# A six-block decoder on one core: the turned context kept in DRAM by the first pass, a block-diagonal D product, and two steps moved in the last block

## The chip, the core and the metric

One core of a Trainium2 chip runs the whole kernel. The metric is the device time of one execution in microseconds (us), as a median over runs. The core has TensorE (PE, matrix products; PEld is its weight load), VectorE (DVE), ScalarE (ACT), GpSimd (POOL) and SyncE (SP), which here only issues DMAs.

## The reference, cut to what matters

The input `x` has 16 sequences of 256 tokens and 256 features, the context `ctx_1024` has the same shape, and all is float32. Six blocks follow one another; each adds its result to `x`:

```python
x = x + L0_attn(layernorm(x))            # RWKV-like recurrence, gate, FFN
x = x + L0_xattn(layernorm(x), ctx)      # 16 heads of 64
x = x + L0_ffn(layernorm(x))             # fake-quantised
x = x + L1_attn(layernorm(x))            # scan with 16 states, below
x = x + L1_xattn(layernorm(x), ctx)      # one head, below
x = x + L1_ffn(layernorm(x))             # int8 weights

# L1_attn
delta = mean(softplus(x @ W_delta.T + b_delta), -1)
dA, dBx = exp(delta * -exp(A_log)), delta * (x @ B.T)
h[t] = dA[t] * h[t-1] + dBx[t];  y = h @ C.T + D * x      # D: one factor per feature

# L1_xattn
q = query @ W.T + b
out = softmax(q @ ctx.T, -1) @ ctx
```

## The kernel before

The kernel has two passes over the 16 sequences. The first, `pass_a`, computes the first two blocks and writes two scratch tensors to DRAM; `pass_bc` computes the quantised FFN up to its hidden tensor, and then, in its last part (tiles named `d_...` in the profile), the down projection and the last three blocks.

Both passes are software pipelines written out by hand. A round k works on up to five sequences at different stages, each engine has its own program for a round, and all waits are semaphores. The first five and the last four rounds are unrolled and the eleven between are a hardware loop. In the last part the stages of round k are a = k (down projection, first norm), b = k-1 (scan block), c = k-2 (second norm, query, scores), e = k-3 (weighting of the context) and d = k-4 (int8 FFN, output). It has 20 rounds, k = 0 to 19; b is there for k = 1 to 16, and e for k = 3 to 18.

PE's round in the last part has this order, by the use of its PSUM bank: `z(b)` (the delta product from `y1T`), `pT(e)` (turn the softmax numerators `ex`), `cxT(c)` (turn the context, four 128x128 transposes), `pv(e)`, `yqT(d)`, `y2T(c)`, `bx(b)` (the B product from `y1T`), `skip_product(b)` (the D term, into bank `yo`), `out(d)`, `mean_step(b)`, `down(a)`, `q(c)`, `s(c)` (scores, from `qT` and `cxT`), `state_out(b)` (into `yo`), `y1T(a)` (turn the first norm's result).

ACT's round copies these banks out. Its order is: `round_hidden(a)` (`d_hr`), `za` (absolute value of z), copy of `pT`, `zr`, exponential and logarithm of `za`, copy of `yqT`, copy of `cxT`, `decay(b)` (`d_dA` and `d_dlt`), copy of `y2T`, `query_bias(c)` (`d_qT`), the two exponentials `d_ex` of the scores, and last the copy of `y1T`, for which the next round's `z` waits.

DVE's round goes quantise(d), second_norm(c), quantise_hidden(a), attended(e), last_out(d), scan(b) (whose first instruction `d_dbx` frees the bank of `bx`), down(a), first_norm(a), score_max(c), recurrent(b) (`d_x<-d_R,d_res`, which reads `yo`).

The eight PSUM banks go round over a list of uses (`Shared`). The use number i has bank i modulo 8, and PE waits in `claim` until the use before it on this bank was read. Before the change `q` shares its bank with `pv`, and `bx` shares its own with none.

The D term is computed with a diagonal matrix held in two chunks of 128 rows by 256 columns, of which half the columns of each chunk are zero. A float32 matmul of the source is two instructions in the profile; a transpose is one.

In `pass_a`, SP's queue is in order. It loads the factors of the recurrence for eight groups u of each sequence (`spread_v`, 512 KB each, into four `state` buffers): the load of group u waits until DVE has read group u-4 of the same ring (`rS_done`). The context is turned there as well, for the keys and values of the first cross attention, into the tile `cxT`, which stays in use until the next round.

Of the kernel before, what the change touches and what calls it, by code (L numbers as in the profile page):

```python
# [198 lines left out]
def pass_a(nc, w, x_d, ctx_d, x2_d, y2_d, v_d, amax_col):  # L199
# [39 lines left out]
    with ExitStack() as ctx:  # L239
# [86 lines left out]
        v_out, out_done = flag("v_out", 32), flag("out_done", 32)  # L326
        vb_in = [flag(f"vb_in{n}", 32) for n in range(4)]
# [35 lines left out]
        def _(sp):  # L363
# [39 lines left out]

            def store(e):
                sp.wait_ge(*Dn.emptied("x2", e))
                sp.dma_start(rows_of(x2_d, e), x2[:]).then_inc(out_done.sem, 16)
                sp.wait_ge(*y2_done.at(e))
                sp.dma_start(rows_of(y2_d, e), y2[:]).then_inc(out_done.sem, 16)

            def body(f, s, a, b, e):  # L410
# [5 lines left out]
                if s is not None:  # L416
                    spread_v(s, 3)
                    spread_v(s, 4)
                    spread_v(s, 5)
                    spread_v(s, 6)  # L420
# [24 lines left out]
            sp.wait_ge(*out_done.at(B - 1))  # L445

# [79 lines left out]
        def _(act):  # L526
# [128 lines left out]
            def body(f, s, a, b, e):  # L655
# [47 lines left out]
                if a is not None:  # L703
                    evacuate("oT", a, oT[:])
                    evacuate("cxT", a, cxT[:])
# [788 lines left out]
def pass_bc(nc, w, ctx_d, x2_d, y2_d, y2_max, out_d):  # L1494
# [11 lines left out]
    with ExitStack() as ctx:  # L1506
# [345 lines left out]
        with ExitStack() as ctx2:  # L1852
# [8 lines left out]
            cx, cxT, cxe = sb2("cx", [P, TT, D]), sb2("cxT", [P, C, T]), sb2("cxe", [P, TT, D])  # L1861
# [15 lines left out]
                       [("z", B_), ("pT", E_), ("cxT", C_), ("pv", E_), ("yqT", D_), ("y2T", C_), ("bx", B_),  # L1877
# [34 lines left out]
            def _(sp):  # L1912
                def body(a, b, c, e, d):
# [4 lines left out]
                    if c is not None:  # L1918
                        if later(c):
                            sp.wait_ge(*R.filled("cxT", c - 1))  # L1920
                        sp.dma_start(cx[:], rows_of(ctx_d, c)).then_inc(cx_in.sem, 16)
# [4 lines left out]
                    if b is not None:  # L1926
                        if later(b):
                            sp.wait_ge(*R.emptied("yo", b - 1))
                        sp.wait_ge(*x3_done.at(b))
                        sp.dma_start(res[:], x3[:]).then_inc(x3_kept.sem, 16)  # L1930
                    if c is not None:
                        if later(c):
                            sp.wait_ge(*R.emptied("pv", c - 1))
                        sp.wait_ge(*R.emptied("yo", c))
                        sp.dma_start(x4e[:], x4[:]).then_inc(x4e_in.sem, 16)
# [34 lines left out]
            def _(act):  # L1970
# [35 lines left out]
                def body(a, b, c, e, d):  # L2006
# [16 lines left out]
                    if c is not None:  # L2023
                        evacuate("cxT", c, cxT)
                    if b is not None:
                        decay(b)
                    if c is not None:
                        evacuate("y2T", c, y2T)
                        query_bias(c)
                        act.wait_ge(*max_done.at(c))  # L2030
# [7 lines left out]
                    if a is not None:  # L2038
                        evacuate("y1T", a, y1T)
# [143 lines left out]
            def _(pe):  # L2183
# [46 lines left out]
                def skip_product(b):  # L2230
                    claim("yo", b)
                    for t in range(TT):
                        for kc in range(C):
                            pe.matmul(R.tile("yo")[:, t * D:(t + 1) * D], lhsT=y1T[:, kc, t * P:(t + 1) * P],  # L2234
                                      rhs=ddiag[:, kc, :], start=t == 0 and kc == 0, stop=False)
# [8 lines left out]
                def body(a, b, c, e, d):  # L2244
# [6 lines left out]
                    if c is not None:  # L2251
                        pe.wait_ge(*cx_in.at(c))
                        turn("cxT", c, cx)
# [10 lines left out]
                    if b is not None:  # L2264
                        small("bx", b, lambda kc: bT[:, kc, :], y1T)
# [10 lines left out]
                    if c is not None:  # L2276
# [3 lines left out]
                        pe.wait_ge(*R.emptied("cxT", c))  # L2280
# [10 lines left out]
def build(nc, w, out):  # L2291
# [3 lines left out]
    y2_d = nc.dram_tensor("y2_scratch", (B, T, D), F32).ap()  # L2295
    v_d = nc.dram_tensor("v_scratch", (B, D, T), F32).ap()
    with nc.sbuf_tensor("y2_max", [P, 1], F32) as y2_max:
        pass_a(nc, w, x_d, ctx_d, x2_d, y2_d, v_d, y2_max)
        pass_bc(nc, w, ctx_d, x2_d, y2_d, y2_max, out)
# [21 lines left out]
```

## Time and profile before

| | |
|---|---|
| median of 3 runs | 2080.75 us (2078.48 to 2081.98) |
| profiled execution, its own time | 2075.49 us |
| its span, first to last instruction | 2073.7 us |
| PE busy | 1814.2 us (87%) |
| DVE busy | 1543.3 us (74%) |
| ACT busy | 1180.3 us (57%) |
| `pass_a`, start of the span to about | 1590 us, rounds of 90.2 us |
| last part of `pass_bc`, from 1699.7 us to the end | 374 us, rounds of 20.5 us |

The profile is one execution. "Busy" is the time in which an engine had an instruction in it; PE's instructions overlap, so a row's duration for x8 instructions is a little longer than the step to the next row, and prices of PE work are read as differences of start times. In a timeline row, the bracket tells how long the engine was idle before it and what released it.

### The profile page before, as it was taken

What the parts mean: (1) busy time and instruction counts of PE and PEld (TensorE: products, weight loads), DVE (VectorE), ACT (ScalarE), POOL (GpSimd) and SP (SyncE); (2) the same over time, 40 slices, a digit from 0 to 9 for tenths busy, and PEclk for the clock granted to TensorE, in tenths of its full rate; (3) what the DMA queues carried; (4) which work ended last, traced back from release to release, by engine and by line L of the source; (5) the groups of instructions that cost most, each with busy time, mean ns of one, the idle gap of its engine ahead of it and who ended that gap; (6) DMA issues with size and microseconds to landing.
All of it is one profiled execution on the core that took longest, in us unless ns stands there. A gap on an engine that the chain in (4) does not pass through costs nothing. (4 is left out here: it accounts for less than half of the span.)

```text
span 2073.7 us, 32876 instructions
## 1 busy us (share of the span) xinstructions
PE 1814.2 (87%) x10236; PEld 1292.8 (62%) x10236; DVE 1543.3 (74%) x3079; ACT 1180.3 (57%) x2873; POOL 386.3 (19%) x276
## 2 busy tenths in 40 slices
PE   3478999999999999999999999999974758888985
PEld 2256777777777777777777777776752225555653
DVE  3989787787978778787878878774325784777775
ACT  1125666666666666656656666666772435555552
POOL 1123122121312212131221213112000000222222
PEclk8679999999999999999999999999996778999998
DMA  7422213222121222212132221210002111212221
GB/s 221 103 72 67 71 48 82 63 70 79 52 76 49 80 67 64 79 51 76 51 84 65 67 72 51 74 44 21 6 16 76 55 35 46 82 67 85 71 76 46
DMA packets 80706, 137.77 MB, mean 66 GB/s; under 512 B 6044, under 2 KB 57096, under 8 KB 80392
## 3 DMA queue, kind: packets, MB, share of 16 engines
q1 hardware_dynamic: 79208, 135.86, 22.9%
q10 hardware_dynamic: 1440, 1.18, 0.2%
q8 instruction: 31, 0.51, 0.1%
q14 instruction: 27, 0.22, 0.0%
HBM read 107.66 MB, written 16.78 MB: 60 GB/s over the span
## 5 line engine op out<-in xcount | busy, mean ns | idle before, releaser
L866 DVE TENSOR_TENSOR_SCAN a_state<-a_dT,a_state 128x256 f32<-128x256 f32 x512 | 352.3, 750 | 7.3 <-ACT a_dT L584 0.3
L466 POOL TENSOR_TENSOR a_rstd<-a_var,a_mhalf 128x2 f32<-128x2 f32 x80 | 111.1, 1388 | 852.7 <-DVE a_var L931 423.3
L628 ACT ACTIVATE a_ex<-a_S,a_nmax 128x256 f32<-128x256 f32 x512 | 238.1, 476 | 50.4 <-DVE a_nmax L942 48.7
L647 ACT ACTIVATE a_exT<-a_X 128x512 f32<-128x512 f32 x256 | 153.1, 598 | 185.7 <-PE a_X L1300 184.2
L942 DVE TENSOR_REDUCE a_nmax<-a_S 128x2 f32<-128x512 f32 x256 | 162.6, 676 | 117.9 <-PE a_S L1286 117.9
L637 ACT ACTIVATE a_ex<-a_ex,a_erec 128x256 f32<-128x256 f32 x512 | 217.1, 500 | 7.6 <-DVE a_erec L947 7.6
L858 DVE TENSOR_TENSOR a_state<-a_state,a_kT 128x1024 f32<-128x1024 f32 x128 | 162.9, 1273 | 13.1 <-DMA a_state<-v_scratch 13.1
L1315 PE MATMUL a_V<-a_exT,a_xv 128*64 128x256 f32 x1024 | 141.4, 397 | 34.2 <-ACT a_exT L647 34.2
L1300 PE MATMUL a_X<-a_ident,a_ex 128*128 128x128 f32 x1024 | 157.4, 277 | 11.9 <-ACT a_exT L647 8.8
L877 DVE TENSOR_TENSOR a_rS<-a_state,a_rT 128x1020 f32<-128x1020 f32 x128 | 155.7, 1216 | 8.3 <-PE a_O L1214 3.4
L1300 PEld LDWEIGHTS a_X<-a_ident,a_ex 128*128 128x128 f32 x1024 | 123.8, 141 | 50.5 <-issue 19.2
L1286 PE MATMUL a_S<-a_xkT,a_xqT 64*128 64x256 f32 x1024 | 148.5, 409 | 0.0
L947 DVE RECIPROCAL a_erec<-a_esum 128x4 f32<-128x4 f32 x128 | 22.4, 175 | 146.6 <-ACT a_ex L628 145.0
L1148 PE MATMUL a_D<-a_cxT,a_wkv 128*128 128x256 f32 x512 | 127.6, 393 | 1.0 <-ACT a_cxT L541 0.7
L1148 PE MATMUL a_D<-a_hzT,a_wq 128*128 128x256 f32 x512 | 124.9, 387 | 0.0
L1157 PE MATMUL a_D<-a_wkv,a_cxT 128*128 128x256 f32 x512 | 123.7, 385 | 0.0
L1148 PE MATMUL a_D<-a_hzT,a_w 128*128 128x256 f32 x512 | 122.7, 389 | 0.9 <-ACT a_hzT L608 0.9
L1315 PEld LDWEIGHTS a_V<-a_exT,a_xv 128*64 128x64 f32 x1024 | 63.7, 137 | 95.0 <-ACT a_exT L647 49.1
L1286 PEld LDWEIGHTS a_S<-a_xkT,a_xqT 64*128 64x128 f32 x1024 | 90.1, 190 | 47.8 <-issue 38.2
L1326 PE MATMUL a_D<-a_wout,a_xoT 128*128 128x256 f32 x512 | 118.8, 386 | 0.0
L1262 PE MATMUL a_D<-a_w,a_gT 128*128 128x256 f32 x512 | 117.3, 382 | 0.0
L488 POOL TENSOR_TENSOR a_orstd<-a_ovar,a_mhalf 128x32 f32<-128x32 f32 x16 | 100.8, 6298 | 57.6 <-DVE a_ovar L884 57.6
(293 smaller groups left out, 3485.1 us busy)
## 6 DMA issues: line engine op xcount, KB each, us to landing
a_state<-v_scratch SPq DMA_DIRECT2D x128, 512.0 KB
a_x<-in_x SPq DMA_DIRECT2D x16, 256.0 KB, 12.0
v_scratch<-a_vT SPq DMA_DIRECT2D x32, 128.0 KB
a_xm<-in_x SPq DMA_DIRECT2D x16, 256.0 KB, 2.7
a_cx<-in_ctx SPq DMA_DIRECT2D x16, 256.0 KB, 2.9
a_xr<-a_xw SPq DMA_DIRECT2D x16, 256.0 KB, 2.5
x_scratch<-a_x SPq DMA_DIRECT2D x16, 256.0 KB, 6.0
y_scratch<-a_y SPq DMA_DIRECT2D x16, 256.0 KB, 2.2
```

The lines of the kernel that those rows point to most:

```text
L628: ins = act.activation(ex[n % 4][:, t, :], s_bank[i][:, t * T:(t + 1) * T], ACT.Exp, bias=nmax[:, n, t:t + 1], accum_out=esum[:, n, t:t + 1])
L637: ins = act.activation(ex[n % 4][:, t, :], ex[n % 4][:, t, :], ACT.Copy, scale=erec[:, n, t:t + 1])
L647: act.activation(exT[i][:], x_bank[:], ACT.Copy).then_inc(x_free.sem, 1)
L858: dve.tensor_tensor(state[u % 4][:], state[u % 4][:], kT[:, u // NJ, :].unsqueeze(1).to_broadcast([P, NG, T]), ALU.mult).then_inc(kv_done. ...
L866: ins = dve.tensor_tensor_scan(state[u % 4][:, k, :], dT[:, u // NJ, :], state[u % 4][:, k, :], 0.0, ALU.mult, ALU.add)
L877: dve.tensor_tensor(rS[u % 2][:, :, 1:T], state[u % 4][:, :, 0:T - 1], rT[:, u // NJ, 1:T].unsqueeze(1).to_broadcast([P, NG, T - 1]), ALU.mult
L942: dve.tensor_reduce(nmax[:, 2 * p + i, :], s_bank[i][:].rearrange("p (t k) -> p t k", t=TT), AX, ALU.max, negate=True).then_inc(nmax_done. ...
L1148: ins = pe.matmul(Dn.tile(use)[:, k * T:(k + 1) * T], lhsT=weight[:, kc, (first + k) * P:(first + k + 1) * P], rhs=act_cols[:, kc, :], sta ...
L1157: ins = pe.matmul(Dn.tile(use)[:, t * D:(t + 1) * D], lhsT=act_cols[:, kc, t * P:(t + 1) * P], rhs=weight[:, kc, first:first + D], start=k ...
L1286: ins = pe.matmul(s_bank[i][:, t * T:(t + 1) * T], lhsT=xqT[half, p, t * P:(t + 1) * P], rhs=xkT[half, p, :], start=True, stop=True)
L1300: ins = pe.transpose(x_bank[:, c * T + t * P:c * T + (t + 1) * P], ex[n % 4][:, t, c * P:(c + 1) * P], ident[:])
L1315: ins = pe.matmul(p_bank[i * DH:(i + 1) * DH, (p % 2) * T:(p % 2 + 1) * T], lhsT=xv[:, kc, n * DH:(n + 1) * DH], rhs=exT[i][:, kc, :], sta ...
```

## The change

The first pass also stores its turned context `cxT` to a DRAM scratch tensor `ct_scratch`, and the last part loads that instead of loading and turning the context itself. On SP in `pass_a` the store is issued between the loads of group 5 and group 6, and waits until ACT has written `cxT`. ACT waits for the store of the sequence before, ahead of writing `cxT`. In the last part the turning on PE and the copy on ACT go. The load goes into `cxT` itself and stands behind the copy of `res` in SP's queue. It waits until the scores of the sequence before have read the tile. The product `bx` is moved to the place where the context was turned. The D product uses only the 128 columns of each chunk that are not zero. On ACT the copy of `y1T` is moved from behind the exponentials of the scores to ahead of the wait for their maximum. The list of bank uses has one entry less, so that `q` now shares its bank with `bx`, `s` with `pv`, and `dd` with `z`.

```diff
@@ pass_a, SP
+            def store_context(a):
+                sp.wait_ge(*Dn.emptied("cxT", a))
+                sp.dma_start(rows_of(ct_d, a), cxT[:]).then_inc(ct_out.sem, 16)
@@
                     spread_v(s, 5)
+                if a is not None:
+                    store_context(a)
+                if s is not None:
                     spread_v(s, 6)
@@
             sp.wait_ge(*out_done.at(B - 1))
+            sp.wait_ge(*ct_out.at(B - 1))
@@ pass_a, ACT
                     evacuate("oT", a, oT[:])
+                    if later(a):
+                        act.wait_ge(*ct_out.at(a - 1))
                     evacuate("cxT", a, cxT[:])
@@ pass_bc, last part: banks
-                       [("z", B_), ("pT", E_), ("cxT", C_), ("pv", E_), ("yqT", D_), ("y2T", C_), ("bx", B_),
+                       [("z", B_), ("pT", E_), ("bx", B_), ("pv", E_), ("yqT", D_), ("y2T", C_),
                         ("yo", B_), ("out", D_), ("dd", B_), ("down", A_), ("q", C_), ("s", C_), ("y1T", A_)], B, 4)
@@ SP
-                    if c is not None:
-                        if later(c):
-                            sp.wait_ge(*R.filled("cxT", c - 1))
-                        sp.dma_start(cx[:], rows_of(ctx_d, c)).then_inc(cx_in.sem, 16)
@@
                         sp.dma_start(res[:], x3[:]).then_inc(x3_kept.sem, 16)
+                    if c is not None:
+                        if later(c):
+                            sp.wait_ge(*R.filled("s", c - 1))
+                        sp.dma_start(cxT[:], rows_of(ct_d, c)).then_inc(cx_in.sem, 16)
@@ ACT
-                    if c is not None:
-                        evacuate("cxT", c, cxT)
                     if b is not None:
                         decay(b)
                     if c is not None:
                         evacuate("y2T", c, y2T)
                         query_bias(c)
+                    if a is not None:
+                        evacuate("y1T", a, y1T)
+                    if c is not None:
                         act.wait_ge(*max_done.at(c))
@@
                         ins.then_inc(R.free_sem("s"), 1)
-                    if a is not None:
-                        evacuate("y1T", a, y1T)
@@ PE
-                            pe.matmul(R.tile("yo")[:, t * D:(t + 1) * D], lhsT=y1T[:, kc, t * P:(t + 1) * P],
-                                      rhs=ddiag[:, kc, :], start=t == 0 and kc == 0, stop=False)
+                            pe.matmul(R.tile("yo")[:, t * D + kc * P:t * D + (kc + 1) * P],
+                                      lhsT=y1T[:, kc, t * P:(t + 1) * P], rhs=ddiag[:, kc, kc * P:(kc + 1) * P],
+                                      start=t == 0 and kc == 0, stop=False)
@@
-                    if c is not None:
-                        pe.wait_ge(*cx_in.at(c))
-                        turn("cxT", c, cx)
+                    if b is not None:
+                        small("bx", b, lambda kc: bT[:, kc, :], y1T)
@@
                     if b is not None:
-                        small("bx", b, lambda kc: bT[:, kc, :], y1T)
                         skip_product(b)
@@
-                        pe.wait_ge(*R.emptied("cxT", c))
+                        pe.wait_ge(*cx_in.at(c))
                         to_rows("s", c, qT, cxT, [P] * C)
```

## Rows read from the trace of the kernel before

**Rows 1.** The page: busy tenths of PE and its granted clock, 40 slices.
```profile
PE   3478999999999999999999999999974758888985
...
PEclk8679999999999999999999999999996778999998
```

**Rows 2.** Timeline of PE over one loop round of the last part.
```profile
1873.36 1.99 PE L2201 MATMUL d_R<-d_y1T,c_wdeltaT 128*128 128x256 f32 x8 [0.77 <-ACT d_y1T L1976]
...
1875.62 0.60 PE L2193 MATMUL d_R<-c_ident,d_cx 128*128 128x128 f32 x4
1877.02 1.99 PE L2210 MATMUL d_R<-d_cxe,d_pT 128*128 128x256 f32 x8 [0.80 <-ACT d_pT L1976]
...
1879.61 1.04 PE L2218 MATMUL d_R<-d_y1T,c_bT 128*16 128x256 f32 x4
1880.58 1.99 PE L2234 MATMUL d_R<-c_ddiag,d_y1T 128*128 128x256 f32 x8
1882.41 0.60 PE L2210 MATMUL d_R<-c_wqT,d_yqT 128*128 128x256 bf16 x4
...
1886.49 1.99 PE L2201 MATMUL d_R<-d_y2T,c_wxT 128*128 128x256 f32 x8
1889.49 1.99 PE L2210 MATMUL d_R<-d_cxT,d_qT 128*128 128x256 f32 x8 [1.00 <-ACT d_qT L1995]
...
1892.47 0.66 PE L2193 MATMUL d_R<-c_ident,d_y 128*128 128x128 f32 x4
1893.89 1.99 PE L2201 MATMUL d_R<-d_y1T,c_wdeltaT 128*128 128x256 f32 x8 [0.77 <-ACT d_y1T L1976]
```

**Rows 3.** Timeline of ACT in the same round.
```profile
1875.47 0.84 ACT L1980 ACTIVATE d_za<-d_R,c_cols 128x256 f32<-128x256 f32 x2 [0.78 <-PE d_R L2201]
...
1880.03 0.58 ACT L1976 ACTIVATE d_yqT<-d_R 128x512 bf16<-128x512 bf16 x1
...
1885.24 0.36 ACT L2004 ACTIVATE d_dlt<-d_R 16x256 f32<-16x256 f32 x1
...
1892.24 0.47 ACT L2035 ACTIVATE d_ex<-d_R,d_nmax 128x256 f32<-128x256 f32 x1 [2.88 <-DVE d_nmax L2114]
...
1893.16 0.60 ACT L1976 ACTIVATE d_y1T<-d_R 128x512 f32<-128x512 f32 x1
1893.65 1.57 ACT L1988 ACTIVATE d_hr<-c_hid,c_inv 128x1536 f32 x1
```

**Rows 4.** Timeline of DVE in the same round.
```profile
1872.10 0.69 DVE L2145 TENSOR_TENSOR d_x<-d_R,d_res 128x512 f32<-128x512 f32 x1 [0.42 <-PE d_R L2240]
...
1883.27 0.88 DVE L2136 SCALAR_TENSOR_TENSOR d_o<-d_R,d_yscale,c_wscale 128x256 f32<-128x256 f32 x2
1885.70 0.41 DVE L2105 TENSOR_TENSOR d_dbx<-d_R,d_dlt 16x256 f32<-16x256 f32 x1 [1.56 <-ACT d_dlt L2004]
```

**Rows 5.** Timeline of PE in `pass_a`: a float32 product of 128 columns, and what follows.
```profile
706.14 1.15 PE L1223 MATMUL a_D<-a_by_head,a_ocT 128*128 128x128 f32 x8 [0.49 <-DVE a_ocT L846]
707.22 1.13 PE L1286 MATMUL a_S<-a_xkT,a_xqT 64*128 64x256 f32 x8
```

**Rows 6.** Timelines of SP, ACT and DVE in one round of `pass_a`.
```profile
705.52 18.64 SPq L396 DMA_DIRECT2D a_state<-v_scratch  x3
728.10 0.54 SPq L402 DMA_DIRECT2D a_xr<-a_xw  x1
...
735.83 0.60 ACT L541 ACTIVATE a_cxT<-a_D 128x512 f32<-128x512 f32 x1
...
761.73 1.19 DVE L858 TENSOR_TENSOR a_state<-a_state,a_kT 128x1024 f32<-128x1024 f32 x1
```

**Rows 7.** The page: DMA issues, KB each, median us from issue to landing.
```profile
a_x<-in_x SPq DMA_DIRECT2D x16, 256.0 KB, 12.0
```

**Rows 8.** Timeline of PE in unrolled rounds of the last part (k = 2, then k = 3).
```profile
1731.83 3.78 PE L2201 MATMUL d_R<-d_y1T,c_wdeltaT 128*128 128x256 f32 x8 [0.69 <-ACT d_y1T L1976]
...
1737.55 1.99 PE L2234 MATMUL d_R<-c_ddiag,d_y1T 128*128 128x256 f32 x8
1739.87 1.04 PE L2226 MATMUL d_R<-d_zr,c_one_mean 128*16 128x256 f32 x4 [0.33 <-ACT d_za L2020]
...
1754.09 1.99 PE L2210 MATMUL d_R<-d_cxe,d_pT 128*128 128x256 f32 x8 [0.54 <-ACT d_pT L1976]
```

More of the change, by code:

```diff
@@ L196, in clear, with pass_a @@
         return self.free_sem(use), self._before(use, b)
-def pass_a(nc, w, x_d, ctx_d, x2_d, y2_d, v_d, amax_col):
+def pass_a(nc, w, x_d, ctx_d, ct_d, x2_d, y2_d, v_d, amax_col):
     B, T, D = x_d.shape
@@ L326, in pass_a @@
         v_out, out_done = flag("v_out", 32), flag("out_done", 32)
+        ct_out = flag("ct_out", 16)
         vb_in = [flag(f"vb_in{n}", 32) for n in range(4)]
@@ L1491, in _, with pass_bc @@
             rounds(pe, body)
-def pass_bc(nc, w, ctx_d, x2_d, y2_d, y2_max, out_d):
+def pass_bc(nc, w, ctx_d, ct_d, x2_d, y2_d, y2_max, out_d):
     B, T, D = ctx_d.shape
@@ L1860, in pass_bc @@
             dA, dlt, dbx, hs = (sb2(n, [NS, T]) for n in ("dA", "dlt", "dbx", "hs"))
-            cx, cxT, cxe = sb2("cx", [P, TT, D]), sb2("cxT", [P, C, T]), sb2("cxe", [P, TT, D])
+            cxT, cxe = sb2("cxT", [P, C, T]), sb2("cxe", [P, TT, D])
             ex = sb2("ex", [P, TT, T])
@@ L2295, in build @@
     y2_d = nc.dram_tensor("y2_scratch", (B, T, D), F32).ap()
+    ct_d = nc.dram_tensor("ct_scratch", (B, D, T), F32).ap()
     v_d = nc.dram_tensor("v_scratch", (B, D, T), F32).ap()
     with nc.sbuf_tensor("y2_max", [P, 1], F32) as y2_max:
-        pass_a(nc, w, x_d, ctx_d, x2_d, y2_d, v_d, y2_max)
-        pass_bc(nc, w, ctx_d, x2_d, y2_d, y2_max, out)
+        pass_a(nc, w, x_d, ctx_d, ct_d, x2_d, y2_d, v_d, y2_max)
+        pass_bc(nc, w, ctx_d, ct_d, x2_d, y2_d, y2_max, out)
 def kernel(**inputs):
```

## The prediction, made before the changed kernel was run

> **What bounds the kernel now.** I read the page's slices first [rows 1]. PE is at nine tenths or more through most of `pass_a` (the first 30 or so slices), and between 70 and 90% in the last part, with TensorE granted 2.4 GHz except where the last part fills. So `pass_a` has no room for a gain unless PE work leaves it, and the change takes none away there. The last part has PE waits in each round. That is where to look.
>
> The second view is PE's timeline of one loop round [rows 2]. The round is 1893.89 - 1873.36 = 20.53 us, and PE is held up three times in it: 0.77 us before `z` (for the copy of `y1T`), 0.80 us before `pv` (for the copy of `pT`), and 1.00 us before the scores (for `qT`). All else on PE is back to back, so the round is the sum of PE's work and three short waits. An edit pays if it takes PE work out of a back-to-back stretch, or fills or shortens one of these waits. The third view, ACT and DVE in the same round [rows 3, 4], tells what stands behind each wait.
>
> **The change part by part, last part first.**
>
> *The turned context.* PE's four transposes start at 1875.62 and `pv` waits anyway until 1877.02 [rows 2]. This wait is set by ACT, which can't start `za` before `z` is full and copies `pT` behind it. Taking the transposes out alone buys nothing: they lie in a stretch of 1877.02 - 1875.62 = 1.40 us that PE has to sit through.
>
> *`bx` into that place.* Where it stands now, it costs 1880.58 - 1879.61 = 0.97 us of a back-to-back stretch [rows 2]. In its new place it has 1.40 us of room and needs 0.97, so it is covered in full. Gain 0.97 us. Without this cover it would gain nothing.
>
> *The D product in 128 columns.* It costs 1882.41 - 1880.58 = 1.83 us for eight instructions [rows 2]. The same form with 128 columns stands in `pass_a` and takes 707.22 - 706.14 = 1.08 us for eight [rows 5]. Gain 1.83 - 1.08 = 0.75 us. It isn't half of 1.83 (0.92), so I take the row. Bounds: nothing, if the weight load set the step, and 0.92.
>
> The Trainium skill (TensorE: Matmul & The Clock Gate, section on LDWEIGHTS) gives a weight load a time that depends on the columns loaded alone, here 128 / 1.2 = 107 ns as an estimate. By that page eight steps would take 0.86 us and the gain would be 0.97; the row's step of 135 ns is longer, and the row is what the sum uses.
>
> *The copy of `y1T` ahead of the exponentials.* It looks like a gain of the two exponentials, 1893.16 - 1892.24 = 0.92 us [rows 3], because the chain runs over them. But PE has turned `y1T` only at 1892.47 + 0.66 = 1893.13 [rows 2], and ACT starts the copy at 1893.16. The moved copy can't start sooner. Gain 0. What it costs: the exponentials start behind the copy, at 1893.65 where `d_hr` starts now, and need 0.92 us; `d_hr` then starts at 1894.57 and, with 1.57 us of which 0.10 overlaps the next, frees ACT at 1896.04. `za` would start at 1893.89 + (1875.47 - 1873.36) = 1896.00 now [rows 2, 3]. So `za`, `pT` and `pv` come 0.04 us later. In unrolled rounds ACT has less slack: `pv` waits there only 0.54 us instead of 0.80 [rows 8], so the delay is up to 0.2.
>
> *What is late next.* Three releases come close once PE is 1.7 us ahead. (1) `out` needs the copy of `yqT`, which ends at 1880.61 + 0.04, and PE restarts 0.13 us behind such a copy (1893.76 to 1893.89), so at 1880.78; PE is there at 1882.41 - 1.72 + 0.04 = 1880.73 [rows 2, 3]. That costs 0.05. (2) `q` now shares its bank with `bx` and so waits for DVE's `d_dbx`. DVE is done with `last_out` at 1883.27 + 0.88 = 1884.15, and `d_dlt` ends 1.63 us sooner than 1885.60, at 1883.97, so `d_dbx` runs from about 1884.2 to 1884.65 [rows 3, 4]; PE could start `q` at 1884.8 and comes to it at 1886.49 - 1.63 = 1884.86. It is a tie, no loss by this count. (3) The load of `cxT` is issued when `yo` has been read, about 1872.8 [rows 4], and even at 12 us, the slowest median of the page [rows 7], it lands ahead of the scores. The copies of `cxT` that leave ACT lie ahead of an ACT wait for the mean product, and buy nothing.
>
> Sum of a loop round: 0.97 + 0.75 - 0.04 - 0.05 = 1.63 us, the new round 18.90 us. Eleven loop rounds give 17.9. Unrolled rounds with b and e (k = 3, 4, 16) lose more to (1) and to the exponentials; I take 1.4 each, 4.2 in all. The rounds k = 1 and 2 gain nothing, since the mean product waits there for ACT's logarithm (0.33 us at 1739.87 in k = 2 [rows 8]), and rounds 17 to 19 have neither `bx` nor D product. Last part: -22 us.
>
> *`pass_a`.* The store waits for ACT's `cxT`, written at 735.83 + 0.60 = 736.4. SP is in order, and behind the store stand the load of group 6, the copy into `xr` (now 728.10) and the load of group 7. The load of group 6 is issued by 705.52 + 18.64 = 724.2 now and would be at about 737: 13 us later [rows 6]. DVE needs it at 761.73. From 737 that leaves 24 us, and the slowest DMA of the page lands after 12 [rows 7]. The 256 KB ahead of it and the copy and load behind it share the engines, and all of them are in before 761. `xr` is read in the next round, and group 7 is needed after group 6. ACT's wait for the store of the round before is for a DMA done some 80 us ago. So `pass_a` changes by 0; bounds 0 and +2 for 16 more waits.
>
> The profiled execution took 2075.49 us, its span 2073.7. It would become 2053.4. The median of the runs is 5.3 us above it, so 2080.75 - 22 = 2058.7 us.
>
> **The rivals.** *(A) DVE becomes the bound* through the bank that `q` shares with `bx`. The tie in (2) is within 0.1 us, and each round in which DVE is slower costs what it is late. For it: the old round had 1.56 us of slack there [rows 4], the new one has none. If `d_dbx` is 0.5 us late in each of 14 rounds, 7 us are gone: 2066. Against: DVE's own chain is dense, but it starts from PE's `yo` and moves with PE.
>
> *(B) The D product doesn't get cheaper* than 1.83 us, and the weight load sets the step. Then 14 x 0.75 = 10.5 us are missing: 2069. Against: rows 5 are the same form.
>
> *(C) The clock.* In k = 2 PE starts `z` at half the clock (3.78 us instead of 1.99 [rows 2, 8]). With the transposes and half the D product gone, PE sits idle some 1.5 us longer ahead of the mean product, where it waits for ACT. If the granted clock falls back there, about 9 us of work run at 1.2 GHz and half of the gain is lost: 2067. [...] In k = 1 PE was idle 1.5 us in the same place and its clock stayed up, so I give it little.
>
> *(D) Slower: group 6 lands late in `pass_a`.* It needs the load to land more than 24 us after its issue; from there each microsecond costs up to 16, one a round, and 1.4 us of lateness eat the whole gain. At 3 us late: 2080.75 - 22 + 48 = 2107. Against it stand the 12 us of rows 7. For it: five transfers now start together.
>
> *(E) The gaps just move:* PE arrives sooner and waits longer for `pT`, `qT` and `y1T`, with nothing gained. This would need an engine other than PE to set the round; only DVE is near it. 2079.
>
> **How the numbers follow.** The forecast has 0.72, A 0.09, B 0.04, C 0.05, D 0.04, E 0.04; 0.02 is left for a larger gain. The predicted time is 2058.7. The forecast's own range is 2054 (the D product at half, and the unrolled rounds like the loop) to 2063 (1.3 us a round). With A, B and C up to 2069 it holds some nine tenths; I set 2053 to 2068, which leaves out D, E and part of B. Within 0.2% (4.2 us, about what a measurement of this kernel can tell from none) lies E, above it D: faster 0.91, same 0.04, slower 0.05.
>
> **What would show it.** In PE's timeline of a loop round: `bx` between `pT` and `pv`, with `pv` still waiting about 0.45 us; the D product at 1.08 us for eight; `z` still waiting 0.77 us behind `y1T`, the exponentials behind that copy; the round 18.9 us instead of 20.53. `q` should follow `down` without a wait; one of 0.2 us or more there, released by `d_dbx`, is rival A. In `pass_a` a round should stay at 90.2 us and the multiply of group 6 should wait for no DMA; if it does, D. `z` at 3.78 us in more rounds than k = 1 and 2, or the mean product at double time, is C.

## The result, and the profile after

The changed kernel takes 2052.63 us (median of 4 runs, 2051.24 to 2053.48) beside 2080.03 us for the kernel before (4 runs); the ratio is 0.9867 with a 95% interval of 0.985 to 0.9884. It is faster, as forecast, but by 27.4 us instead of 22, and 0.4 us below the forecast's range. Over all runs of this study the kernel before has a median of 2077.8 us (95 runs, 2067.8 to 2085.2) and the changed one 2053.0 us (14 runs, 2048.2 to 2057.8). The gain is better put at 25 us (24.8 between the two medians).

The profiled execution of the changed kernel took 2053.23 us, its span is 2051.4 us. The spans differ by 22.3 us: 20.6 us in the last part (from its first `d_hr` to the end 353.5 us, was 374.0) and 1.7 ahead of it, where the change should do nothing. PE's slices look as before [rows 1]:

```profile
PE   3578999999999999999999999999984575888885
...
PEclk8679999999999999999999999999997787999998
```

PE's timeline over one loop round answers to [rows 2]:

```profile
1862.67 1.99 PE L2211 MATMUL d_R<-d_y1T,c_wdeltaT 128*128 128x256 f32 x8 [0.69 <-ACT d_y1T L1987]
1864.50 0.60 PE L2203 MATMUL d_R<-c_ident,d_ex 128*128 128x128 f32 x4
1865.03 1.04 PE L2228 MATMUL d_R<-d_y1T,c_bT 128*16 128x256 f32 x4
1866.45 1.97 PE L2220 MATMUL d_R<-d_cxe,d_pT 128*128 128x256 f32 x8 [0.38 <-ACT d_pT L1987]
...
1868.91 1.06 PE L2244 MATMUL d_R<-c_ddiag,d_y1T 128*128 128x128 f32 x8
1870.08 0.61 PE L2220 MATMUL d_R<-c_wqT,d_yqT 128*128 128x256 bf16 x4
...
1874.18 1.99 PE L2211 MATMUL d_R<-d_y2T,c_wxT 128*128 128x256 f32 x8
1877.29 1.97 PE L2220 MATMUL d_R<-d_cxT,d_qT 128*128 128x256 f32 x8 [1.12 <-ACT d_qT L2006]
...
1880.24 0.66 PE L2203 MATMUL d_R<-c_ident,d_y 128*128 128x128 f32 x4
1881.59 1.99 PE L2211 MATMUL d_R<-d_y1T,c_wdeltaT 128*128 128x256 f32 x8 [0.69 <-ACT d_y1T L1987]
```

The round is 1881.59 - 1862.67 = 18.92 us; the forecast was 18.90. Cut at the same instructions, the two rounds compare so (start to start, us):

| stretch | before | after | difference |
|---|---|---|---|
| `z` to `pv` | 3.66 | 3.78 | +0.12 |
| `pv` to the next of `bx` or D product | 2.59 | 2.46 | -0.13 |
| `bx` in its old place | 0.97 | 0 | -0.97 |
| D product to `out` | 1.83 | 1.17 | -0.66 |
| `out` to `q` | 4.08 | 4.10 | +0.02 |
| `q` to the scores | 3.00 | 3.11 | +0.11 |
| scores to `y1T` | 2.98 | 2.95 | -0.03 |
| `y1T` to `z` | 1.42 | 1.35 | -0.07 |
| round | 20.53 | 18.92 | -1.61 |

ACT in the same rounds (answers to [rows 3]), and DVE (answers to [rows 4]):

```profile
1869.45 0.58 ACT L1987 ACTIVATE d_yqT<-d_R 128x512 bf16<-128x512 bf16 x1
...
1880.94 0.60 ACT L1987 ACTIVATE d_y1T<-d_R 128x512 f32<-128x512 f32 x1 [3.88 <-PE d_R L2203]
1881.43 0.47 ACT L2047 ACTIVATE d_ex<-d_R,d_nmax 128x256 f32<-128x256 f32 x1
...
1882.33 1.58 ACT L1999 ACTIVATE d_hr<-c_hid,c_inv 128x1536 f32 x1
1883.80 0.84 ACT L1991 ACTIVATE d_za<-d_R,c_cols 128x256 f32<-128x256 f32 x2
```

```profile
1872.61 0.88 DVE L2146 SCALAR_TENSOR_TENSOR d_o<-d_R,d_yscale,c_wscale 128x256 f32<-128x256 f32 x2
1873.40 0.40 DVE L2115 TENSOR_TENSOR d_dbx<-d_R,d_dlt 16x256 f32<-16x256 f32 x1
```

`out` starts 0.05 us behind the end of the copy of `yqT` (1870.03), so part of the 1.17 us above is a wait. `z` starts 0.05 us behind the copy of `y1T` (1881.54). `d_dbx` has lost all its idle time (1.56 us in [rows 4]) and ends at 1873.80, 0.38 us before `q` starts. DVE's scan `d_hs` behind it now meets GpSimd's addition into `d_o` in the loop rounds and takes 1.60 us instead of 0.68; PE waits for nothing behind it.

In `pass_a` the store and the load of group 6 go out where they were expected, and DVE's multiply waits for no DMA (answers to [rows 6]; timelines of SP and DVE):

```profile
735.98 0.42 SPq L407 DMA_DIRECT2D ct_scratch<-a_cxT  x1
736.63 0.67 SPq L397 DMA_DIRECT2D a_state<-v_scratch  x1
...
761.25 1.19 DVE L869 TENSOR_TENSOR a_state<-a_state,a_kT 128x1024 f32<-128x1024 f32 x1
```

Not every round is 18.92 us. Between the starts of `z` of k = 1 to 16 the changed kernel has 20.40, 18.57, 17.79, 18.82, 18.92, 19.48, 18.92, 18.93, 18.92, 19.46, 18.92, 18.92, 19.48, 18.92, 18.92 us; the kernel before had 19.27, 18.85, 19.52, 20.28, 20.53, 21.28, then 20.53 or 20.54 eight times, and 20.45. The rounds of 19.48 and 21.28 have a cause that the prediction doesn't name. DVE and POOL in such a round of the changed kernel, with what PE then waits for:

```profile
1882.70 1.85 DVE L2071 TENSOR_SCALAR d_y<-d_x,d_mv,d_rstd 128x256 f32<-128x256 f32 x2 [0.32 <-issue]
1883.11 1.29 POOL L1965 TENSOR_TENSOR d_rb<-d_x,c_bias 128x512 f32<-128x512 f32 x1
1887.51 0.40 PE L2203 MATMUL d_R<-c_identb,d_yq 128*128 128x128 bf16 x4 [0.18 <-DVE d_yq L2110]
1888.14 0.65 PE L2203 MATMUL d_R<-c_ident,d_y 128*128 128x128 f32 x4 [0.23 <-DVE d_y L2071]
```

The same pair in the kernel before, in its one long loop round and then in an ordinary one:

```profile
1812.10 1.80 DVE L2061 TENSOR_SCALAR d_y<-d_x,d_mv,d_rstd 128x256 f32<-128x256 f32 x2 [0.38 <-issue]
1812.46 1.30 POOL L1954 TENSOR_TENSOR d_rb<-d_x,c_bias 128x512 f32<-128x512 f32 x1
...
1833.32 0.74 DVE L2061 TENSOR_SCALAR d_y<-d_x,d_mv,d_rstd 128x256 f32<-128x256 f32 x2 [0.32 <-issue]
1833.73 1.48 POOL L1954 TENSOR_TENSOR d_rb<-d_x,c_bias 128x512 f32<-128x512 f32 x1
```

`d_y` are two instructions. In the ordinary round both are done in 0.74 us and GpSimd's addition takes 1.48 us. In the long one the addition takes 1.3 us and the pair on DVE 1.8 us or more: it ends just behind the addition (1884.55 and 1884.40). In the changed kernel's long round the addition starts 0.41 us behind the pair's start, and so it does in the ordinary round of before: the trace doesn't show what decides which of the two gets in first. The Trainium skill (SBUF, "Who interferes with whom") says that a VectorE instruction in a two-port mode and a GpSimd instruction shut each other out for a whole instruction, and that the order of issue decides who waits. That the pair ends just behind the addition agrees with it; in which mode the pair runs, the trace doesn't show.

### The profile page after: what moved, and what is told of

Same layout as the page of the kernel before. It is cut to its first block and busy times, and to the rows that moved or that the text cites. A ratio compares the mean times of both kernels' runs of the same rounds, so it can differ in the third digit from the quotient of the medians.

```text
span 2051.4 us, 32781 instructions
## 1 busy us (share of the span) xinstructions
PE 1791.7 (87%) x10172; PEld 1276.1 (62%) x10172; DVE 1552.5 (76%) x3079; ACT 1172.3 (57%) x2857; POOL 391.4 (19%) x276
## 5 line engine op out<-in xcount | busy, mean ns | idle before, releaser
L1311 PEld LDWEIGHTS a_X<-a_ident,a_ex 128*128 128x128 f32 x1024 | 123.1, 141 | 50.5 <-issue 19.2
```

Source lines behind the costliest of these rows:

```text
L1311: ins = pe.transpose(x_bank[:, c * T + t * P:c * T + (t + 1) * P], ex[n % 4][:, t, c * P:(c + 1) * P], ident[:])
```

## The experiments

Each experiment was run beside the kernel before on the same chip, and the ratio is to that. "Clean round" is the commonest loop round without a disturbance. The loop rounds are k = 5 to 15.

### Is it the first pass? The store alone

```diff
 as the change in pass_a; the last part as before
```

> Before, with the first pass's store and both of its waits, but nothing that loads it. Theory (the pass absorbs it): same as before within 2 us, rounds of 90.2 us, group 6's load issued at cxT instead of after group 2, no wait of DVE for it. Rival (the first pass gave part of the extra gain): 3 to 5 us faster. Rival D of the prediction: slower.

2076.50 us (12 runs), ratio 1.0002 (0.9988 to 1.0017). The price of the store is 0, and rival D is out. In its profile the first interval of `z` is 20.41 us (19.27 in the profile of before), though the last part is unchanged: this interval tells nothing of the change.

### The kernel before and the changed one again

> The unchanged kernel against itself. The profile of before took 2075.49 us, its other runs 2078.5 to 2082. Theory 1 (the profiled execution of before was a lucky one, and the last part gained what was forecast): the runs spread over some 4 us, and the new profile lies anywhere between 2075 and 2082, with the loop rounds of the last part at 20.53 us again. Rival (something in unprofiled runs of before costs 5 us that its profile doesn't show): the profile is again near 2075 and the other runs near 2080.

> The changed kernel once more. Theory 1: 2051 to 2055 us in profile and runs, ratio to before between 0.986 and 0.989, loop rounds of 18.92 us with some rounds about 0.5 us longer. Rival: the ratio of the runs stays at 0.9867 while the profile pair gives 0.989.

Before: 2078.52 us (12 runs), ratio 1.0005 (0.9989 to 1.0021). Its second profile has a span of 2076.5 us (was 2073.7), four long rounds instead of one and one round at a lower clock; the intervals of `z` add up to 307.8 us (was 304.5). The changed kernel: 2053.03 us (6 runs), ratio 0.9883 (0.986 to 0.9906).

### One part at a time

The D product alone:

```diff
-  ... yo[:, t*D:(t+1)*D],  rhs=ddiag[:, kc, :]
+  ... yo[:, t*D+kc*P:t*D+(kc+1)*P],  rhs=ddiag[:, kc, kc*P:(kc+1)*P]
```

> Before, with the D product in 128 columns alone. Theory: 0.75 us in each of 14 rounds, 10.5 us faster, loop rounds of 19.78 us. If the weight load set the step: nothing. If half of the product's time went: 12.9 us.

2066.85 us, ratio 0.9958 (0.9944 to 0.9972). Clean round 19.70 us, a gain of 0.83. PE:

```profile
1853.93 1.16 PE L2234 MATMUL d_R<-c_ddiag,d_y1T 128*128 128x128 f32 x8
1854.92 0.60 PE L2210 MATMUL d_R<-c_wqT,d_yqT 128*128 128x256 bf16 x4
```

Eight products now take 0.99 us instead of 1.83. Rival B is out, and the forecast of 1.08 was a little high. Fourteen times 0.83 would be 11.6 us, and 8.7 came: in its profile two rounds are long and four have `z` at a lower clock (below).

`bx` ahead of `pv`, with the context still turned ahead of it:

```diff
-  ("cxT", C_), ("pv", E_), ("yqT", D_), ("y2T", C_), ("bx", B_),
+  ("cxT", C_), ("bx", B_), ("pv", E_), ("yqT", D_), ("y2T", C_),
```

> Before, with bx moved behind the turning of the context, which stays. By the prediction: 0.97 us in each of 14 rounds, 13.6 us faster, loop rounds of 19.57 us where none is disturbed. Rival (no room beside the turning): 20.0 us.

2063.62 us, ratio 0.9945 (0.9931 to 0.9959). Clean round 19.46 us, a gain of 1.07. PE:

```profile
1829.02 0.60 PE L2193 MATMUL d_R<-c_ident,d_cx 128*128 128x128 f32 x4
1829.55 1.04 PE L2218 MATMUL d_R<-d_y1T,c_bT 128*16 128x256 f32 x4
1830.52 1.99 PE L2210 MATMUL d_R<-d_cxe,d_pT 128*128 128x256 f32 x8
```

The turning and `bx` follow each other without a gap, and fill the stretch ahead of `pv`: `z` to `pv` is 3.76 us, 0.1 us more than before. So here too `bx` costs almost nothing, with the turning still in place. The D product behind `y2T` takes 1.73 us instead of 1.83 behind `bx`.

The copy of `y1T` alone:

```diff
+                    if a is not None:
+                        evacuate("y1T", a, y1T)
                     (wait for the maximum, two exponentials)
-                    if a is not None:
-                        evacuate("y1T", a, y1T)
```

> Before, with the copy of y1T moved alone. By the prediction: nothing or 0.04 us a round lost; loop rounds of 20.53 to 20.57 us, and the long ones as before at 21.27, since these are held up at yqT and y2T, which the move doesn't touch. Rival (the move is worth 5 us by itself, as its absence cost the changed kernel): 5 us faster.

2076.24 us, ratio 0.9996 (0.9987 to 1.0006), clean round 20.55 us. Worth nothing here.

The context through DRAM alone:

```diff
 as the change, but: bx behind y2T, D product of 256 columns,
 copy of y1T behind the exponentials
```

> The turned context goes through DRAM and nothing else changes in the last part: bx, the D product of 256 columns and the copy of y1T stand where they were before. Theory (the removal lies in a 1.40 us stretch ahead of pv that PE sits through, and ACT's copy of cxT lies ahead of a wait): loop rounds stay at 20.53, with the long rounds of 21.3 that the kernel before has too; time 2076 to 2079 beside 2078 for the kernel before. Rival (the turning costs by itself, through ACT's copy or through PE's clock): rounds 0.3 us or more shorter, time below 2073.

2080.38 us (10 runs), ratio 1.0007 (0.999 to 1.0025), clean rounds of 20.56 to 20.60 us. Seven of the eleven loop rounds of its profile are long (21.45 us), where the kernel before has one and four in its two. The part that names the change is worth nothing by itself, as forecast.

This kernel also places two differences of the table above, which stand in the loop rounds of every kernel that loads the turned context. `q` to the scores takes 3.09 to 3.12 us instead of 2.98 to 3.00, though the load has landed some 11 us earlier (2.6 to 3.0 us behind its issue). And `z` waits 0.69 us instead of 0.77 for the copy of `y1T`, where nothing is late. Why is not shown; the two nearly cancel.

### The parts together

`bx` and the D product, context turned on PE, `y1T` copied last:

> Before, with bx moved and the D product in 128 columns, but the context still loaded and turned in the last part, nothing stored by the first pass, and the copy of y1T in its old place. PE has 1.40 us between the end of pT and pv; the turning takes 0.44 of it and bx 0.97. Theory (the turned context in DRAM buys nothing): loop rounds of 18.9 us like the changed kernel, 22 to 24 us faster than before. Rival (the turning must leave for bx to fit): a round longer by up to 0.44 us, 6 us less gain.

2062.94 us, ratio 0.9921 (0.9907 to 0.9936). The same with the copy of `y1T` moved, so that only the way through DRAM is missing, twice:

> Before, with bx moved, the D product in 128 columns and the copy of y1T moved, but without the store, the load, or any wait of theirs: the context is still turned on TensorE. Theory (the way over DRAM buys nothing, and what the kernel with y1T in its old place lacked was the move): loop rounds of 18.9 us with a few of 19.5, a ratio to before of 0.988, like the changed kernel. Rival (the turning costs its 0.44 us, or ACT's copy of it 0.6): rounds of 19.3 us, 6 us slower than the changed kernel.

> bx moved, D product of 128 columns, copy of y1T moved, the context still turned on PE; the same kernel as the earlier one without the DRAM path. Theory (the falls of the granted clock to half in most of its loop rounds belong to how the round stands against the clock's own grid in one execution): this second profile has another number of rounds of 20.3, several fewer or none, and the time is 2055 to 2058. Rival (the turning on PE brings the falls about by itself): again more than half of the loop rounds take 20.3 us with z at about 3 us, and the time is 2057 or more.

2057.27 and 2058.47 us, ratios 0.9914 (0.99 to 0.9927) and 0.9919 (0.9891 to 0.9947). The changed kernel with only the copy of `y1T` put back:

> The changed kernel with the copy of y1T back behind the exponentials. Theory (PE turns y1T only when the exponentials are over): loop rounds within 0.1 us of 18.92, the time within 1.5 us of the changed kernel. Rival (the move gave the unforecast part of the gain): rounds longer by 0.3 us or more, 5 us slower than the changed kernel.

2058.26 us, ratio 0.9908 (0.9893 to 0.9923).

All take 4 to 10 us longer than the changed kernel, which the theories on record for the first two and the last had not; the repeat lies between its two expectations, with 4 falls of the clock (below) and 2058.47 us. The two without the way through DRAM have clean rounds of 18.82 us, 0.1 shorter than its 18.92. The two with `y1T` copied last have rounds of 18.82 or 18.83 us too, but only ones that begin with a late `z` and are short by that: over three rounds in a row the second of them takes 19.27 + 19.68 + 18.83, 19.26 us in the mean. The profile of the first shows how the time goes. Its ACT and PE, at the end of a round of 20.18 us and in the next `z`:

```profile
1863.09 0.47 ACT L2035 ACTIVATE d_ex<-d_R,d_nmax 128x256 f32<-128x256 f32 x1 [3.45 <-DVE d_nmax L2114]
...
1864.01 0.59 ACT L1976 ACTIVATE d_y1T<-d_R 128x512 f32<-128x512 f32 x1
1864.73 3.52 PE L2201 MATMUL d_R<-d_y1T,c_wdeltaT 128*128 128x256 f32 x8 [1.40 <-ACT d_y1T L1976]
```

The maximum came late from DVE, both exponentials stood ahead of the copy, and `z` waited 1.40 us instead of 0.77. Then it ran 3.52 us instead of 1.99: TensorE's clock had fallen from 2.4 to 1.2 GHz in it (granted 0.54 of full speed over these 3.52 us). The kernel without the way through DRAM has such rounds too, with no longer a wait (its second profile, PE):

```profile
1824.97 3.10 PE L2202 MATMUL d_R<-d_y1T,c_wdeltaT 128*128 128x256 f32 x8 [0.77 <-ACT d_y1T L1976]
1827.86 1.06 PE L2194 MATMUL d_R<-c_ident,d_ex 128*128 128x128 f32 x4
...
1845.27 2.93 PE L2202 MATMUL d_R<-d_y1T,c_wdeltaT 128*128 128x256 f32 x8 [0.77 <-ACT d_y1T L1976]
```

The granted clock of the second of these falls, in half microseconds from 0.50 us behind the start of `z` (it is the number behind POOL's; in the half microsecond before it is 1.00):

```profile
1845.77:1846.27 0.50, 0.50 (x3) 0.39 (x3) 0.18 (x2) 0.50 (x3) 0.21 (x1) 0.90 0.76 287
1846.27:1846.77 0.50, 0.50 (x3) 0.38 (x2) 0.47 (x2) 0.50 (x1) 0.50 (x2) 0.50 0.64 238
```

Such a round is 20.30 us instead of 18.82. Counted by `z` above 2.1 us in k = 3 to 16, one profile each unless said (the last four rows are kernels of further down):

| kernel | rounds at a lower clock |
|---|---|
| before (two profiles), copy of `y1T` alone, DRAM alone, store alone | 0, 1, 0, 0, 1 |
| D product alone; `bx` alone | 4; 2 |
| `bx` and D product, turned on PE | 6 |
| the same, `y1T` moved (two profiles) | 7, 4 |
| changed, `y1T` back | 1 |
| changed (three profiles) | 0, 0, 0 |
| changed, transposes put back | 0 |
| turned on PE behind `bx` | 3 |
| changed, GpSimd's addition moved | 3 |
| `out` behind `q`; the same, stored late; that one, turned on PE | 0; 0; 1 |

At 1.48 us a round, 4 or 7 of these falls are 6 or 10 us, enough for what the kernels without the way through DRAM take longer. But the way through DRAM doesn't keep the falls away: the kernel with GpSimd's addition moved has it, and three falls. With `y1T` back in its old place the changed kernel loses by waits instead: in six of its eleven loop rounds `z` waits 1.13 to 1.36 us for it, not 0.69. Do the four transposes on PE bring them on? The changed kernel with four transposes of `y1T` put ahead of `bx`, into its bank; `bx` overwrites them, and nothing else uses their result:

```diff
+                        claim("bx", b)
+                        for f in range(C):
+                            for t in range(TT):
+                                pe.transpose(R.tile("bx")[:, f * T + t * P:...],
+                                             y1T[:, f, t * P:(t + 1) * P], ident[:])
                         small("bx", b, lambda kc: bT[:, kc, :], y1T)
```

> The changed kernel with four transposes on PE put back ahead of bx, at the place where the context was turned; they turn y1T into the bank that bx then overwrites, so their result is used by nothing and ACT copies nothing more than in the changed kernel. Theory (turning on PE, by filling the stretch ahead of pv, lets TensorE's clock fall to half at z in some loop rounds, and this is the 4 to 5 us between the changed kernel and the one without the DRAM path): at least three loop rounds of 20.3 us with z at 2.9 us or more, time 2056 to 2059. Rival (it is not the work on PE but ACT's copy or the DMA path, or chance of the profile): no or one such round, undisturbed rounds of 18.9, time 2052 to 2054.

> The changed kernel once more, on the chip of the one before. Theory and rival both: 2053, ratio to before 0.988; a third profile with no loop round in which z runs at half clock, and one long round in three by the quantising instruction on DVE beside GpSimd's. If a round with z at 3 us does show here, then the kernels that turn on PE differ from it in the number of such rounds, not in having them.

With the transposes 2053.35 us, ratio 0.9888 (0.987 to 0.9906); without, 2052.85 us, ratio 0.9877 (0.9858 to 0.9896). PE of the former:

```profile
1881.29 1.99 PE L2211 MATMUL d_R<-d_y1T,c_wdeltaT 128*128 128x256 f32 x8 [0.69 <-ACT d_y1T L1987]
...
1883.55 0.60 PE L2266 MATMUL d_R<-c_ident,d_y1T 128*128 128x128 f32 x4
1884.08 1.04 PE L2228 MATMUL d_R<-d_y1T,c_bT 128*16 128x256 f32 x4
1885.07 1.98 PE L2220 MATMUL d_R<-d_cxe,d_pT 128*128 128x256 f32 x8
```

No round at a lower clock, the round still 18.92 us. My theory falls: transposes on PE in this place are free, and brought on no fall of the clock in the one profile taken. What else the way through DRAM takes away is ACT's copy, one bank use and another load; which of them matters stays open.

### The shared bank

The kernel without the way through DRAM, with the turning behind `bx` instead of ahead of it:

```diff
-  ("cxT", C_), ("bx", B_), ("pv", E_),
+  ("bx", B_), ("cxT", C_), ("pv", E_),
```

> As the kernel without the DRAM path, but the context is turned behind bx instead of ahead of it. Theory (PE work that fits in the stretch ahead of pv costs nothing, in whichever order): undisturbed loop rounds of 18.8 to 18.9 us, time 2053 to 2058. Rival (the order decides whether the clock falls): no loop round with z above 2.1 us and a time of 2052, or all of them and 2062.

2090.03 us, ratio 1.0059 (1.004 to 1.0078): 32 us slower than its neighbour, and slower than the kernel before. Both theories missed it. The swap moves `bx` one place up in the list, and eight uses behind it now stands `down`. Its DVE and PE:

```profile
1888.81 0.40 DVE L2106 TENSOR_TENSOR d_dbx<-d_R,d_dlt 16x256 f32<-16x256 f32 x1
1886.36 1.03 PE L2227 MATMUL d_R<-d_za,c_one_mean 128*16 128x256 f32 x4
1889.27 2.33 PE L2211 MATMUL d_R<-c_wdT,d_hq 128*128 128x256 bf16 x12 [1.88 <-DVE d_dbx L2106]
```

`down` follows the mean product at once everywhere else; here it waits 1.34 to 1.88 us for `d_dbx` in the loop rounds, and its rounds are 20.2 to 22.7 us. These waits are some 20 us over the rounds, and the profile's `z` intervals add up to 21 and 27 us more than its neighbour's in two profiles; the rest of the 32 isn't traced. This is the mechanism of rival A, one use earlier: in the changed kernel the bank of `bx` goes to `q`, which comes 0.38 us behind `d_dbx`. Rival A did show in the long rounds of the kernels without the way through DRAM: `q` waits 0.24 or 0.25 us there for `d_dbx`.

### The long rounds, and a faster version

In the changed kernel, GpSimd's addition moved to stand behind the second of its three powers:

```diff
+                    (wait for pv) pool.tensor_tensor(rb, x5, bias, ADD)   # behind power(2, e)
-                    (wait for pv) pool.tensor_tensor(rb, x5, bias, ADD)   # ahead of it
```

> The changed kernel with GpSimd's bias add (d_rb) moved from the head of a round to behind its power of the third norm, a round earlier. Theory (the rounds that are 0.55 us longer are those in which this add gets in ahead of VectorE's normalising and holds it up by 1.1 us): no d_y of 1.8 us is left, all loop rounds have one length, about 18.92 us, and the time is 1 to 2 us under the changed kernel. Rival (the add is not the cause, or collides elsewhere): long rounds remain, or every round gets longer.

2057.05 us, ratio 0.9896 (0.9881 to 0.9911). The long `d_y` is gone from the loop, but another DVE instruction meets the addition, in nine of eleven loop rounds (DVE, POOL):

```profile
1879.85 1.58 DVE L2094 TENSOR_TENSOR d_x<-d_x 128x512 f32<-128x512 f32 x1
1879.61 1.27 POOL L1970 TENSOR_TENSOR d_rb<-d_x,c_bias 128x512 f32<-128x512 f32 x1
```

It takes 1.54 to 1.59 us instead of 0.69, most rounds are 19.2 to 19.4 us, and three have a fall of the clock: the kernel takes 4 us more than the changed one, and not 1 to 2 less as expected. Next, from the changed kernel again, `out` between `q` and the scores, where PE waits for ACT anyway, with DVE's `last_out` behind the first norm and GpSimd's last addition behind the power of the first norm:

```diff
-                        to_rows("out", d, yqT, wqT, [P] * C)      # behind the D product
                         to_cols("q", c, wxT, y2T)
+                        to_rows("out", d, yqT, wqT, [P] * C)
                         to_rows("s", c, qT, cxT, [P] * C)
```

> The changed kernel with the product out moved behind q on TensorE, where it waits 1.1 us for qT, VectorE's last_out behind the first norm, and GpSimd's last add behind its power of the first norm. Theory: out (0.54 us) is covered and a loop round takes 18.35 to 18.4 us, 7 us faster than the changed kernel. Rival (VectorE becomes the bound, or collides with GpSimd's add): 18.9 us or longer.

2045.60 us, ratio 0.9841 (0.9828 to 0.9854). It gives a new wait (SP, PE): the output is stored later, the loads stand behind it in SP's queue, and `pv` waits for the one into `cxe` in each loop round, 0.39 to 1.41 us.

```profile
1861.24 0.41 SPq L1949 DMA_DIRECT2D out<-d_o  x1
...
1862.84 0.37 SPq L1932 DMA_DIRECT2D d_cxe<-in_ctx  x1
1866.47 1.99 PE L2220 MATMUL d_R<-d_cxe,d_pT 128*128 128x256 f32 x8 [1.41 <-DMA d_cxe<-in_ctx]
```

So the store is issued behind the next round's loads of `x2` and `cxe`:

```diff
+                    if d is not None and later(d):
+                        store_out(d - 1)      # behind the load of cxe
-                        sp.dma_start(rows_of(out_d, d), o6[:])    # at the round's end
```

> The kernel with out behind q, and SP's store of the output moved behind the next round's loads, so that these don't wait for GpSimd's last add. There pv waited 1.41 us for the DMA into cxe. Theory: this wait falls to 0.4 us, loop rounds to 18.35 us, 2 to 4 us faster than out behind q alone. Rival (that wait was covered): the same time.

2040.97 us (2039.24 to 2042.86), ratio 0.983 (0.9817 to 0.9844): 12 us faster than the changed kernel. PE:

```profile
1870.62 1.99 PE L2215 MATMUL d_R<-d_y2T,c_wxT 128*128 128x256 f32 x8
1872.45 0.60 PE L2224 MATMUL d_R<-c_wqT,d_yqT 128*128 128x256 bf16 x4
1873.73 1.97 PE L2224 MATMUL d_R<-d_cxT,d_qT 128*128 128x256 f32 x8 [0.68 <-ACT d_qT L2010]
```

The wait ahead of the scores is 0.68 us instead of 1.12. `out` doesn't wait for the copy of `yqT` any more, and its loop rounds are 18.20 us, all but the second, which has a long `d_y` (1.81 us) and takes 19.02. The same without the way through DRAM:

> The fastest kernel so far (out between q and the scores, last_out behind the first norm, its store behind the next round's loads), with the context loaded and turned in the last part and no store in the first pass. Theory (the DRAM path is worth nothing by itself): undisturbed loop rounds of 18.2 us as with it; time 2041, within 3 us. Rival (the path is worth about 4 us, as it was between the changed kernel and the one without the path): 2044 to 2047, with some rounds in which z runs at half clock.

2044.49 us (4 runs, 2036.41 to 2049.58), ratio 0.9848 (0.9817 to 0.9878); its profile has clean rounds of 18.18 us and one of 19.88 with `z` at 3.48 us. The intervals overlap: whether the way through DRAM is worth anything here isn't shown.

## Why the prediction was wrong

The mechanism held and the time did not. By its steps:

- **The turning is worth nothing alone.** Right: 1.0007 for the way through DRAM alone, and transposes put back cost 0.5 us in 2053, within the interval. In company with the other edits the way through DRAM is worth some 5 us (2057.9 over ten runs without it, 2053.0 with it), which I had at nothing. The falls of the clock in the profiles without it are enough for that, but what brings them on isn't shown, and one kernel with it has them too.
- **`bx` 0.97 us.** Right; alone it gave 1.07.
- **The D product 0.75 us.** It took 0.90 us instead of 1.08 where nothing stopped it, as in the changed kernel's long rounds (0.99 alone behind `bx`), so the gain was over 0.8; the 0.86 us estimated beside the row was nearer. But `out` then waited more for the copy of `yqT`: 0.66 us net of the two, where the sum had 0.75 - 0.05.
- **The exponentials' delay of 0.04 us.** `z` to `pv` grew by 0.12, but 0.08 of it is `z` itself, which starts 0.65 us behind the start of the copy of `y1T` and no longer 0.73; the stretch from `y1T` to `z` gives 0.07 back. With the copy moved alone `z` to `pv` grew by 0.02. So this term held.
- **Terms that the sum didn't have.** `q` to the scores took 0.11 more, as in all loop rounds with the way through DRAM, and `pv` to the next product 0.13 less. They cancel: that 1.61 us came so near to 1.63 is in part luck.
- **The copy of `y1T` worth 0.** Right in a clean round and alone (0.9996). In the changed kernel putting it back costs 5 us (four runs, 2054.2 to 2061.4): in place ahead, it keeps `z` from standing behind exponentials that wait for DVE.
- **The tie at the bank of `bx`.** No loss, with 0.38 us to spare. The kernel with `down` in that place shows what one lost tie would have cost.
- **`pass_a` 0.** Right.
- **A loop round of 18.90 us, 22 us in the last part.** 18.92 and, between the two profiled executions, 20.6. The eleven loop rounds gave 16.7 of 17.9, since the changed kernel had three long ones and the kernel before one. The unrolled rounds gave 1.73, 1.46 and 1.50 where I had 1.4 each. The rounds k = 1 and 2 lost 0.85; k = 1 takes 20.41 us with the store alone too, and 19.27 in the third profile of the changed kernel, so this isn't the change.
- **Rival C.** `z` and the mean product of k = 2 show what was asked for:

```profile
1731.24 3.50 PE L2211 MATMUL d_R<-d_y1T,c_wdeltaT 128*128 128x256 f32 x8 [0.69 <-ACT d_y1T L1987]
...
1739.00 1.04 PE L2236 MATMUL d_R<-d_zr,c_one_mean 128*16 128x256 f32 x4 [1.81 <-ACT d_za L2031]
```

PE idles 1.81 us ahead of the mean product (0.33 in [rows 8]), and this runs at full clock all the same. The rival is out. So is E: the scores wait 1.12 us instead of 1.00, but the round is 1.61 us shorter.

**The step that failed is the last of the sum: "The median of the runs is 5.3 us above it, so 2080.75 - 22 = 2058.7 us."** It took the 5.3 us between one profiled execution and the median of three runs for a fixed distance, and 2080.75 for the kernel's median. Neither holds. Over 95 runs the kernel before has 2077.8, with runs from 2067.8 to 2085.2, and its second profiled execution took 2078.35. The changed kernel's first took 2053.23 beside a median of 2053.0. Of the 6.1 us between 2058.7 and 2052.63, 3.0 are the distance of 2080.75 from 2077.8, 2.7 are gain (24.8 instead of the sum's 22.1), and 0.4 are four runs of the changed kernel instead of fourteen.

The estimate one line above, 2053.4 for the profiled execution, met 2053.23, and that is in part luck: the last part gave 20.6 of the 22, and 1.7 came from ahead of it. Over the 20 profiles of this study the last part starts anywhere between 1691.4 and 1701.5 us, though the work ahead of it is the same but for the store, which alone cost nothing. Executions differ there by more than the forecast was off.

Where the 2.7 us of gain come from stays open. The sum of one clean round leaves out the disturbed ones. The loop of the first profile of before held one long round of DVE and GpSimd and no fall of the clock, that of its second four and one; a long round cost 0.74 us there and costs 0.55 in the changed kernel, whose three profiles have three or four and no fall. The last part took 374.0 and 377.3 us before and 353.5, 354.4 and 351.1 after, so that one pair of profiles gives a gain of 19.6 and another 26.2.

## What to carry to other kernels

A sum made on one clean round predicts one clean round. Before carrying it to a median, count in the trace how many rounds differ from the commonest one and why, and take the distance between profile and median as noise unless a row explains it. Moving a use in a ring of buffers moves all pairs behind it: write the list out modulo its length and look for the new partners. In this kernel, work placed in a stretch that PE had to sit through was free, and removing it alone was worth nothing; the next gain came from moving `out` into such a stretch, and from looking at what its later end did to the queue of loads.

## What the runs showed of the hardware

- DVE's normalising pair takes 0.74 us or 1.80 to 1.86 us, by whether GpSimd's 128x512 addition gets in between, and the addition 1.48 or 1.30 us. In the changed kernel it is three or four of eleven loop rounds.
- TensorE's clock can fall to half within `z`, behind only 0.69 or 0.77 us of idle time, in some rounds of a loop whose rounds are all alike: granted 1.00 in the first half microsecond of `z`, 0.90 in the next and 0.50 then. A fall costs 1.48 us in a round of 18.82. In successive rounds of 20.3 us `z` takes 3.26, 3.10 and 2.93 us: the fall comes later in it each time (the half microsecond with 0.90 has 0.72 one round earlier), so it isn't tied to a place in the program's round. The Trainium skill (TensorE: Matmul & The Clock Gate, "HAM oscillation") tells of falls behind idle gaps in which PE waits for data; here, in the kernel that turns the context on PE, `z` waits 0.77 us in the rounds that fall and in those that don't, and an idle gap of 1.81 us ahead of the mean product was followed by full clock. What makes some orders prone to it stays open.
- Eight float32 products of 128 columns with a weight load each take 0.90 us behind a transpose and 0.99 us behind the product `bx`, which has 16 columns of weights.
